# Reordering four places of a two-layer gated attention kernel: opening, last attention group, entry to the second attention, end

**Profiler page.** The page is one execution under the profiler, slowest core; times in us unless marked ns, Lnnn a source line. Parts: engine busy times, 40 slices in busy tenths (PEclk is TensorE's granted clock), DMA queues, the critical chain, the costliest instruction groups (busy, mean ns, idle before and its releaser), DMA issues.

```text
span 907.0 us, 13926 instructions
## 1 busy us (share of the span) xinstructions
PE 874.9 (96%) x4784; PEld 707.9 (78%) x4784; DVE 608.6 (67%) x1061; ACT 326.4 (36%) x590; POOL 417.3 (46%) x423
## 2 busy tenths in 40 slices
PE   6999999999999999999999999999999999989993
PEld 4878878987877897887897787778789999557772
DVE  5876575356576537567536657768899887879446
ACT  4424124214214222312421411423266678552231
POOL 4652253153063225235315316334898866828551
PEclk9999999999999999999999999999999999999997
DMA  9020120011021002012001100203155220763458
GB/s 325 21 93 1 35 93 1 12 45 50 1 82 47 4 9 92 0 35 92 0 12 46 47 1 1 83 1 117 43 131 169 73 77 15 267 243 126 164 158 318
DMA packets 42343, 71.02 MB, mean 78 GB/s; under 512 B 7081, under 2 KB 14826, under 8 KB 42098
## 3 DMA queue, kind: packets, MB, share of 16 engines
q1 hardware_dynamic: 37170, 58.00, 19.8%
q0 software_dynamic: 3680, 12.06, 4.0%
q10 hardware_dynamic: 1440, 0.24, 0.2%
HBM read 53.64 MB, written 10.23 MB: 70 GB/s over the span
## 4 chain that ended last, share of the span: by engine, by line
PE 85%; DVE 7%; issue 3%; ACT 1%; another core or an unknown queue 1%; POOL 1%; ACTq 1%; DVEq 1%; DMA 0%; POOLq 0%
PE ps L1435 17%; PE ps L1437 17%; PE ps L1436 17%; PE ps L1560 6%; PE ps L1552 6%; PE ps L1693 6%; PE ps L1568 3%; PE ps L1681 3%; PE ps L1674 2%; DVE ps L1404 1%; DVE w_lo L1291 1%; PE ps L1851 1%; PE ps L1766 1%; PE ps L1858 1%
## 5 line engine op out<-in xcount | busy, mean ns | idle before, releaser
L564 POOL TENSOR_TENSOR q_t<-rot_a,rot_b 128x512 f32<-128x512 f32 x64 | 82.6, 1291 | 148.2 <-DVE rot_b L1011 148.2
L1009 DVE TENSOR_TENSOR rot_a<-ps,cos 128x512 f32<-128x512 f32 x80 | 55.1, 689 | 80.9 <-PE ps L1437 80.3
L1435 PE MATMUL ps<-xt_hi,wq_hi 128*128 128x512 f32 x256 | 107.6, 420 | 1.5 <-DVE rot_b L1011 1.4
L1435 PE MATMUL ps<-wo_hi,at_hi 128*128 128x512 f32 x256 | 106.7, 417 | 0.4 <-DVE at_lo L1112 0.4
L1437 PE MATMUL ps<-xt_hi,wq_lo 128*128 128x512 f32 x256 | 101.1, 395 | 0.0
L1436 PE MATMUL ps<-xt_lo,wq_hi 128*128 128x512 f32 x256 | 101.0, 394 | 0.0
L798 ACT ACTIVATE ps<-ps 128x512 f32<-128x512 f32 x64 | 37.2, 582 | 177.0 <-PE ps L1552 177.0
L1437 PE MATMUL ps<-wo_hi,at_lo 128*128 128x512 f32 x256 | 100.2, 392 | 0.0
L811 ACT ACTIVATE at_hi<-ps 128x512 fp32r<-128x512 f32 x64 | 38.2, 597 | 171.6 <-PE ps L1568 171.6
L1436 PE MATMUL ps<-wo_lo,at_hi 128*128 128x512 f32 x256 | 99.8, 390 | 0.0
L1117 DVE TENSOR_TENSOR X<-ps,X 128x512 f32<-128x512 f32 x64 | 44.2, 690 | 74.4 <-PE ps L1437 74.1
(11 more groups left out here) (228 smaller groups left out, 2067.0 us busy)
## 6 DMA issues: line engine op xcount, KB each, us to landing
wq_raw<-in_wq SPq DMA_DIRECT2D x8, 1024.0 KB, 5.2
wo_raw<-in_wo SPq DMA_DIRECT2D x8, 1024.0 KB, 5.1
w_raw<-in_we SPq DMA_DIRECT2D x8, 1024.0 KB, 7.0
X<-in_x SPq DMA_DIRECT2D x4, 512.0 KB, 12.7
wk_raw<-in_wk SPq DMA_DIRECT2D x8, 256.0 KB, 2.8
q_t<-in_ctx_t SPq DMA_DIRECT2D x2, 1024.0 KB, 10.0
wv_raw<-in_wv SPq DMA_DIRECT2D x4, 512.0 KB, 4.4
ctx_s<-in_ctx SPq DMA_DIRECT2D x8, 256.0 KB, 3.1
```

Source lines behind the costliest of these rows:

```text
L564: nc.gpsimd.tensor_tensor(dst, rot_a[:, r % 2, :], rot_b[:, r % 2, :], ALU.add).then_inc(rope_ok, 1)
L1009: nc.vector.tensor_tensor(heads(rot_a[:, r % 2, :]), heads(bank), bcast(cos[:, :], 4), ALU.mult)
L1435: nc.tensor.matmul(dst, w_hi, x_hi, start=start and k == 0, stop=False)
```

**Starting point.**

| | before |
|---|---|
| time, median of 3 runs | 910.49 us (910.38 to 910.6) |
| profiled execution, its own time | 908.82 us |
| its span in the trace | 907.0 us |
| PE (TensorE matmul) busy | 874.9 us (96%) |
| DVE (VectorE) busy | 608.6 us (67%) |
| ACT (ScalarE) busy | 326.4 us (36%) |
| POOL (GpSimd) busy | 417.3 us (46%) |
| chain of waits that ended last | PE 85%, DVE 7%, issue 3% |
| PE busy in tenths, 40 slices | 6999999999999999999999999999999999989993 |
| granted TensorE clock, tenths | 9999999999999999999999999999999999999997 |

**Reference program.**

```python
x = x + tanh(g_xattn[0]) * attention_0(layernorm(x), ctx, ctx, mask)   # 32 query heads, 8 key heads, rotary, logits capped by tanh
x = x + tanh(g_ffn[0])   * base_plus_lora(layernorm(x))                # x @ W_base.T + b + sum over 4 active adapters, softmax-weighted
x = x + tanh(g_xattn[1]) * attention_1(layernorm(x), ctx, mask)        # 4 patches of 128 columns, 8 heads, softmax, gelu, Wo
x = x + tanh(g_ffn[1])   * experts(layernorm(x))                       # top 2 of 8 experts, relu(x @ W_e + b_e), mean of the two
```

**Change tried.** In the opening, GpSimd computes the value weights' remainders before the first two row scales, VectorE normalises the first row block after the second half of the context's remainders, and TensorE makes five instead of three products whose result nobody uses (keep_warm). In the last group VectorE takes the statistics of a batch after the remainder of the attention rows instead of before. At the entry to the second attention TensorE makes the first context product and the first two scores before the last low-rank output, VectorE takes the first maximum and subtraction before the last mixed batch, and one unused product is gone; s_max and s_sub are placed behind p_t, o_inv and o_n in memory instead of before them. At the end, four of the eight first result additions come before the last bias sum.

```diff
@@ -262,11 +262,11 @@
 
         place[0] = at_1 + 8 * KT * D
         o_t = sb("o_t", [P, B, D])
-        s_max = sb("s_max", [P, 2, 4])
-        s_sub = sb("s_sub", [P, 2, D])
         p_t = sb("p_t", [P, 2, D])
         o_inv = sb("o_inv", [P, 2, PATCH * H1])
         o_n = sb("o_n", [P, 2, PATCH * E1])
+        s_max = sb("s_max", [P, 2, 4])
+        s_sub = sb("s_sub", [P, 2, D])
         assert place[0] <= at_1 + 24 * KT * D
 
         place[0] = at_xt
@@ -586,9 +586,9 @@
                 rope_sum(g + 1, 1)
 
             wk_split(0)
+            wv_split(0)
             row_scale(0, 0, 0)
             row_scale(0, 1, 1)
-            wv_split(0)
             for b in range(2, 6):
                 row_scale(0, b, b % 2)
             for k in range(KT):
@@ -988,10 +988,10 @@
             row_stats(0, 0, 0, x_in[0])
             row_stats(0, 1, 1, x_in[0])
             ctx_lo(0)
-            first_rows_of(0)
             ve.wait_ge(consts_in, 16 * N_SMALL)
             nc.vector.tensor_scalar(prior_e[:, :], prior_b[:, :], 1e-12, None, ALU.add).then_inc(prep_v, 1)
             ctx_lo(1)
+            first_rows_of(0)
             first_rows_of(1)
 
             nc.vector.tensor_copy(active_f[:, :], active_i[:, :]).then_inc(prep_v, 1)
@@ -1115,8 +1115,6 @@
                 def add(b):
                     ve.wait_ge(wo_mm, CREDIT + B * g + b + 1)
                     nc.vector.tensor_tensor(X[:, b, :], ps[:, 7, :], X[:, b, :], ALU.add).then_inc(x1_ok, 1)
-                    if last and b >= 1:
-                        row_stats(1, b - 1, (b - 1) % 2, x1_ok, B * LAST)
 
                 for r in range(2, 8):
                     rotate(g, r)
@@ -1137,12 +1135,16 @@
                     if last and KT <= b < KT + 2:
                         first_rows(b - KT, b - KT)
                     lo_of(b)
+                    if last and b >= 2:
+                        row_stats(1, b - 2, b % 2, x1_ok, B * LAST)
                 if not last:
                     rotate(g + 1, 0)
                     rotate(g + 1, 1)
                 else:
                     mix(0, 0, first=True)
                 add(B - 1)
+                if last:
+                    row_stats(1, B - 2, 0, x1_ok, B * LAST)
 
             with ve.Fori(0, LAST) as g:
                 group(g)
@@ -1214,8 +1216,9 @@
 
             def batch(b, j, first=False, more=True, last=False):
                 for u in range(H1):
-                    row_max(b, u)
-                    less_max(b, u)
+                    if u > 0 or not first:
+                        row_max(b, u)
+                        less_max(b, u)
                     if u == 0 and more and not first:
                         ve.wait_ge(qk_mm, CREDIT + b + 1)
                         rows(b + 2, j, h)
@@ -1259,9 +1262,11 @@
                 if b == B - 3:
                     evict(1, 1, 7)
                     ones_row(1)
-            mixed(B - 1, 1)
             ve.wait_ge(va_ok, CREDIT + PADS + 2)
             values(0, 0)
+            row_max(0, 0)
+            less_max(0, 0)
+            mixed(B - 1, 1)
 
             batch(0, 0, first=True)
             for b in range(1, B):
@@ -1403,6 +1408,10 @@
                 bank = ps[:, 4 + i % 4, :]
                 nc.vector.tensor_tensor(bank, bank, be_b[:, bass.ds(e, 1), :], ALU.add).then_inc(td_ok, 1)
 
+            def first_results(b):
+                ve.wait_ge(yl_ok[b // 4], 32)
+                nc.vector.scalar_tensor_tensor(X[:, b, :], y_in[:, b, 0, :], tanh_g[:, 3:4], X[:, b, :], ALU.mult, ALU.add).then_inc(y0_ok, 1)
+
             vector_lo = [*range(2 * KT, 4 * KT), *range(5 * KT - 1, 8 * KT, 2)]
             for n in vector_lo[:2]:
                 expert_lo(n)
@@ -1412,12 +1421,14 @@
             for i in range(NT):
                 if i + 1 < NT:
                     rows_lo(i + 1)
+                if i == NT - 1:
+                    for b in range(B // 2):
+                        first_results(b)
                 biased(i)
                 for n in vector_lo[4 + 2 * i:6 + 2 * i]:
                     expert_lo(n)
-            for b in range(B):
-                ve.wait_ge(yl_ok[b // 4], 32)
-                nc.vector.scalar_tensor_tensor(X[:, b, :], y_in[:, b, 0, :], tanh_g[:, 3:4], X[:, b, :], ALU.mult, ALU.add).then_inc(y0_ok, 1)
+            for b in range(B // 2, B):
+                first_results(b)
             for b in range(B):
                 ve.wait_ge(y_ok[b // 2], 32)
                 ve.wait_ge(y0_ok, CREDIT + b + 1)
@@ -1483,7 +1494,7 @@
                     nc.tensor.matmul(ps[:, bank, :], stands, moves, start=True, stop=True)
 
             pe.wait_ge(ones_ok, CREDIT + 3)
-            keep_warm(3, ones[:, :], v_ones[:, 0:2, :, 0:P], 6)
+            keep_warm(5, ones[:, :], v_ones[:, 0:2, :, 0:P], 6)
             first_keys(0)
             value_tile(0, 0, 2)
             value_tile(0, 1, 2)
@@ -1653,8 +1664,6 @@
                 if B - 4 <= b < B - 2:
                     pe.wait_ge(qk_ev, CREDIT + b - B + 4)
                     proj(b - B + 4, b % 2, p_w, 7)
-            lora(B - 1, 1)
-            lora_out(B - 1, 1)
 
 
             def context(b, j):
@@ -1704,8 +1713,6 @@
             def batch(b, j, first=False, more=True, last=False):
 
                 for u in range(H1):
-                    if first and u == 1:
-                        keep_warm(1, ident[:, :], bcast(ident[:, :], KT), 6)
                     if u + 2 < H1:
                         scores(b, j, u + 2)
                     elif not last:
@@ -1727,8 +1734,10 @@
                         turn_out(b - 1, 1 - j)
 
             context(0, 0)
+            lora(B - 1, 1)
             scores(0, 0, 0)
             scores(0, 0, 1)
+            lora_out(B - 1, 1)
             pe.wait_ge(qk_ev, CREDIT + 2)
             proj(2, 0, h, 0)
             context(1, 1)
```

**Effect.** The kernel needs nearly the same time, 0.44% less.

| | before | after |
|---|---|---|
| time, median of 5 runs | 910.49 us (910.35 to 911.02) | 907.05 us (905.84 to 908.17) |
| ratio | | 0.9956, 95% interval 0.994 to 0.9972 |
| profiled execution, its own time (its span) | 908.82 us (907.0 us) | 908.17 us (906.3 us) |
| PE busy | 874.9 us | 876.8 us |
| DVE busy | 608.6 us | 609.7 us |

By the medians the kernel is 3.4 us (0.38%) faster, and the interval of the ratio lies wholly under 1. The two profiled executions differ by 0.65 us only, so the traces are read stage by stage first.

A forecast was written before the change was run, and what follows sets the result against it. The prediction took TensorE (96% busy) to bound the kernel, with VectorE setting the end. Its terms, 0.5 + 1.3 + 1.1 + 2.0 = 4.9 us, gave 905.6 us, with 8 in 10 for 903.6 to 907.8 us.

The forecast's parts named there:

- Opening: Start of the kernel: VectorE's idle 1.08 us before 24.13 us, less 0.53 us for the moved normalisation; 0.5 us won.
- Last group: Last attention group: statistics and a normalisation stand ahead of the remainder that TensorE needs; 1.3 us won.
- The charge for the turning of rows: Last three batches of the last group: about 0.35 us of their 1.4 us excess is turning rows instead of scores.
- Entry: Entry to the second attention: first maximum and subtraction fill VectorE's idle 1.26 us at the last low-rank product; 1.1 us won.
- End: Tail, set by VectorE: four moved additions fill its idle 2.08 us ahead of the last bias sum; 2.0 us won.
- The rival: Second attention's entry: clock falls without the removed product, bias sum may undo the tail; 915.5 us; slower by over 0.2%: 0.04.

**Why the sum came out near, with two terms too small and two too large.**

The main cause of the gain is the last attention group. With only its row statistics put back ahead of the remainder that TensorE waits for, the kernel took 909.45 us instead of 907.05 us, and the first output sum of the second attention came 2.2 us later. The opening adds 1.2 us, the entry to the second attention 0.4 to 0.6 us, the end next to nothing. Up to the first output sum of the second attention the changed kernel is 3.66 us ahead in the trace, and 3.4 us faster in the medians. The prediction was 905.6 us, a gain of 4.9 us.

- Opening, forecast 0.5 us: the limit that it named held, but the term was too small. The prediction took VectorE's idle 1.08 us as all that can be won, and charged 0.53 us for the normalisation moved out of a gap. The charge failed: the four context remainders before it shrank from 3.37 us to 2.50 us, because GpSimd's subtraction of the value weights now ends before they start. The value products, which wait for that subtraction, came 1.19 us earlier, and the opening gave as much. With three unused products instead of five, in an execution whose clock was full at the first key products, it gave the same within 0.06 us. In the kernel before the clock was low from 12.0 to 15.4 us, and no run has the new order at that clock.
- Last group, forecast 1.3 us: right in mechanism, too small. In the kernel before, the chain that ended last left TensorE in this group for VectorE's statistics (0.69 us each) and the remainder behind them; in the changed kernel it stays on TensorE. The prediction took the excess of the last three batches (1.4 us), less 0.35 us for the turning of rows, plus a little. The stretch from the first to the last value product shrank from 36.71 us to 34.68 us, 2.0 us. The last three batches gave 1.7 us of it (16.54 to 14.83 us), the four before them 0.3 us (20.17 to 19.85 us). The charge for the turning of rows was not due: the batch with it took 4.95 us, its neighbours 4.93 and 4.95 us.
- Entry, forecast 1.1 us: the gap was filled as forecast. The second maximum came 1.5 us earlier than the stages before account for. The step that failed is that this lasts. A batch later, the normalisation of 0.54 us now falls beside GpSimd's work, whose place had not moved with the entry, and takes 1.71 us; 1.1 us is gone at that instruction. With the entry put back alone, the first output sum came only 0.56 us later. With the normalisation cut to 8 of 512 columns it still took 1.46 us and ended with GpSimd's instruction; with GpSimd's instruction cut instead it took 0.58 us, and all behind it came 0.86 us earlier. The Trainium skill, SBUF — State Buffer, section "Who interferes with whom", says that a tensor_scalar in a two-port mode and a GpSimd instruction take a shared port pair in turn, and that the loser blocks for the whole instruction. These two runs agree: the width of VectorE's instruction hardly mattered (1.46 us for 8 columns), that of GpSimd's did. That the normalisation runs in such a mode is not shown by itself.
- End, forecast 2.0 us: this step failed, and the largest in size. The prediction said that VectorE sets the end, and that the results seemed to be fetched by then. The additions did fill the gap of 2.08 us. But VectorE then waited 0.67 us for the fetch of the first results, so the first store was issued only 1.42 us earlier, and from there to the end of the kernel it took 0.95 us longer, as the stores landed after 3.6 us instead of 2.6 us. That leaves 0.47 us in this pair of traces. With the end alone in its old order the time was 907.10 us, no longer than 907.05 us. The DMA view of the kernel before, asked for 893 to 903 us, shows what was overlooked: forty slices of a quarter microsecond, the engines' busy share in tenths, and GB/s.

```profile
DMA  9999997999999999999999999999999999999999
GB/s 410 393 361 377 360 254 270 369 385 377 369 385 442 410 418 410 385 393 402 402 401 426 402 434 410 442 377 393 402 402 410 401 410 401 393 385 385 385 393 393
```

  VectorE's additions and a full DMA system stood side by side at the end, and taking 1.4 us from VectorE alone bought 0.5 us at most in this pair. With three quarters of the second fetches left out the new order was 0.8 us shorter at the end than the old in the traces. Put at the same mean clock, it was 1.0 +- 0.4 us faster, and by plain medians 0.5 us (905.53 against 906.06 us). That the DMA engines are the limit is thus supported, not settled. The Trainium skill, DMA: Bandwidth & Descriptors, section "Specifications", gives 435 GB/s as the ceiling of the fabric and about 358 GB/s as the limit of one core's HBM. The slices here average 390 GB/s over the 10 us, under the first and over the second; two of them, at 442 GB/s, are over the first too.
- The rival, a clock that falls at the entry for want of the removed product, was not seen: the granted clock was full there. The clock did fall in the routing of the profiled execution, for 13.6 us: the changed kernel came to the routing 3.66 us ahead and started its first expert tile 0.20 us ahead. With the end alone in its old order, in an execution with about 3.4 us of low clock in the routing, that tile started at 809.63 us, 3.39 us ahead of the kernel before. No run shows the low clock as the change's doing: the mean clock of single runs goes from 0.981 to 0.993 in the kernel before and from 0.986 to 0.994 in the changed one, and three unused products instead of five ahead of the first tile left the median at 907.21 us. It is why the two profiles differ by 0.65 us and the medians by 3.4 us.

The range held the measured time, but only because the errors of the terms, +0.7, +0.7, -0.7 and -1.5 us or more, cancel in part; that is luck. The traces' own sum, 1.2 + 2.0 + 0.4 + 0.5 = 4.1 us, is still 0.7 us over the medians. The scatter of the clock is of that size, and where the 0.7 us goes is not shown.

**What to carry to other kernels.**

Before VectorE work is moved to reach the last store earlier, look at the DMA share of that stretch, and at what the moved work waits for: here the DMA engines were full, and the stores took 1.0 us longer to land. A gain won by moving one engine's work lasts only if that work does not slide beside another engine's instruction that shares a resource with it; follow it for one more batch, and compare the duration of the same instruction before and after. And where an execution's clock varies, compare stages by their distances within a trace, and kernels by medians, never two single profiles.

**What the runs showed of the hardware that was not expected.**

A VectorE tensor_scalar of 128x8 took 1.46 us. It was recorded from 665.83 us, GpSimd's key blocks ended at 666.02 us, GpSimd's next instruction ran from 665.99 to 667.26 us, and VectorE was done at 667.29 us. As far as GpSimd's spans show it, and they are rough, the waiting engine did not get its turn between two GpSimd instructions that followed each other closely.

The mean granted clock differs from one execution of the same program to the next, 0.981 to 0.993 in 77 runs of the kernel before, and the time with it, by 907.82 to 915.29 us. In the two traces of before and after the granted clock is full from 16 us to about 796 us. From there to TensorE's last product it is at 1.2 GHz only in the routing, where TensorE makes small products and waits in between, for 3.4 us before and 13.6 us after.
